# Eight of every 102 exponentials of cross-attention move from ScalarE to VectorE; one instruction checks a mask piece

### What does this kernel compute?

```python
scores = jnp.einsum('bhqd,bhkd->bhqk', q, k) / jnp.sqrt(jnp.float32(DEPTH))
scores = scores + mask * jnp.float32(-1000000000.0)
weights = jax.nn.softmax(scores, axis=-1)
ctx = jnp.einsum('bhqk,bhkd->bhqd', weights, v)
```

### Which lines change?

VectorE computes the exponentials of eight steps of each pair (steps 4, 17, 28, 41, 52, 65, 78 and 91), in eight instructions over 128 x 1,024 elements: scores to the bits of a power of two, exponent and mantissa taken apart, and a polynomial of the mantissa times the power. It writes to three buffers of its own. Its polynomial is off by a constant factor, which ScalarE's exponentials are given by a bias. Value batches pair the steps of ScalarE among themselves and those of VectorE among themselves; the latter are multiplied 13 steps after their second step's scores. A mask piece takes one instruction instead of two, and one piece follows each shared step.

```diff
+SERIES = (-0.21226471226050722, 20.58223504426413, 57.433040289120655, 188.4105833123986, 265.38778487217905)
+LEAD = 0.0018775766733948682
+TO_BITS = float(np.log2(np.e) * 2.0 ** 23)
+SHARED = 8
+SHARED_LAG = 13
...
+        self.shared = sorted(shared)
+        self.acts = [s for s in range(self.n) if s not in self.shared]
+        if causal:
+            self.batches = [[s for s in range(self.n) if self.steps[s][0][0] == kt] for kt in range(tiles)]
+            self.batches = [b for b in self.batches if b]
+        else:
+            self.batches = [self.acts[i:i + 2] for i in range(0, len(self.acts), 2)]
+            self.batches += [self.shared[i:i + 2] for i in range(0, len(self.shared), 2)]
         self.batch_of = {s: i for i, b in enumerate(self.batches) for s in b}
+        due = lambda p, b: p * self.n + b[-1] + (SHARED_LAG if b[-1] in self.shared else lag)
+        self.order = sorted(((due(p, b), p, i) for p in range(PAIRS) for i, b in enumerate(self.batches)))
+        self.counts = {(p, i): at + 1 for at, (_, p, i) in enumerate(self.order)}
+        self.ends = {}
+        for _, p, i in self.order:
+            for s in self.batches[i]:
+                for piece in self.steps[s]:
+                    first, _ = self.ends.get((p, piece[1]), (piece, None))
+                    self.ends[p, piece[1]] = (first, piece)
...
-CROSS = Plan("cross", NC_, 4, False)
+CROSS = Plan("cross", NC_, 4, False, [2 * (2 + round(6.1 * j)) + j % 2 for j in range(SHARED)])
...
             def scores(p, s):
                 k = p * pl.n + s
                 if k >= SLOTS:
-                    pe.wait_ge(exped, k - SLOTS + 1)
+                    before = divmod(k - SLOTS, pl.n)
+                    if before[1] in pl.shared:
+                        pe.wait_ge(sem(n + "_taken"), pl.shared_step(*before) + 1)
+                    else:
+                        pe.wait_ge(exped, pl.act_step(*before) + 1)
...
             def values(p, b):
                 steps = pl.batches[b]
-                pe.wait_ge(exped, p * pl.n + steps[-1] + 1)
+                if steps[-1] in pl.shared:
+                    pe.wait_ge(sem(n + "_shared"), pl.shared_step(p, steps[-1]) + 1)
+                else:
+                    pe.wait_ge(exped, pl.act_step(p, steps[-1]) + 1)
                 if b == 0 and p < 2:
                     pe.wait_ge(sem(n + "_ranged"), 2)
                 elif b == 0:
                     pe.wait_ge(evicted, p - 1)
                 for s in steps:
-                    for kt, x, q0, at in pl.steps[s]:
+                    for piece in pl.steps[s]:
+                        kt, x, q0, at = piece
                         for a in range(2):
                             row = 32 * quadrant(a, x)
-                            last = pe.matmul(ps[row:row + VW, 6 + p % 2, q0 - x * BANK:BANK], vx[n][:, 2 * p + a, kt, :],
-                                             ring[:, (p * pl.n + s) % RING, a * BANK + at:a * BANK + at + (x + 1) * BANK - q0],
-                                             start=kt == 0, stop=pl.causal or kt + 1 == pl.tiles, skip_group_check=True)
-                last.then_inc(valued, 1)
-
-            for k in range(PAIRS * pl.n + pl.lag):
+                            first, last = pl.ends[p, x]
+                            if s in pl.shared:
+                                weights = lane[pl.shared_step(p, s) % 3][:, a * BANK:(a + 1) * BANK]
+                            else:
+                                weights = ring[:, pl.act_step(p, s) % RING, a * BANK + at:a * BANK + at + (x + 1) * BANK - q0]
+                            ins = pe.matmul(ps[row:row + VW, 6 + p % 2, q0 - x * BANK:BANK], vx[n][:, 2 * p + a, kt, :],
+                                            weights, start=piece == first if not pl.causal else kt == 0,
+                                            stop=pl.causal or piece == last, skip_group_check=True)
+                ins.then_inc(valued, 1)
+
+            done = 0
+            for k in range(pl.order[-1][0] + 1):
                 p, s = divmod(k, pl.n)
                 if p < PAIRS:
                     if p == 1 and s == 0:
@@ -240,28 +289,51 @@
                         if n == "cross":
                             pe.wait_ge(sem("kfix_cross1"), 64)
                     scores(p, s)
-                if k >= pl.lag:
-                    p, s = divmod(k - pl.lag, pl.n)
-                    if s == pl.batches[pl.batch_of[s]][-1]:
-                        values(p, pl.batch_of[s])
+                while done < len(pl.order) and pl.order[done][0] == k:
+                    values(*pl.order[done][1:])
+                    done += 1
...
         def exponentials(act, pl):
             n = pl.name
             scored, exped, valued = sem(n + "_scored"), sem(n + "_exped"), sem(n + "_valued")
-            for k in range(PAIRS * pl.n):
-                m = pl.wide(k % pl.n)
-                if k >= RING:
-                    p, s = divmod(k - RING, pl.n)
-                    act.wait_ge(valued, p * len(pl.batches) + pl.batch_of[s] + 1)
-                act.wait_ge(scored, k + 1)
-                banks = ps[:, 2 * (k % SLOTS):2 * (k % SLOTS) + 2, 0:m]
-                act.activation(ring[:, k % RING, :].rearrange("p (a n) -> p a n", a=2)[:, :, 0:m], banks, ACT.Exp)\
-                    .then_inc(exped, 1)
+            for p in range(PAIRS):
+                for s in pl.acts:
+                    k, i, m = p * pl.n + s, pl.act_step(p, s), pl.wide(s)
+                    if i >= RING:
+                        before, r = divmod(i - RING, len(pl.acts))
+                        act.wait_ge(valued, pl.counts[before, pl.batch_of[pl.acts[r]]])
+                    act.wait_ge(scored, k + 1)
+                    banks = ps[:, 2 * (k % SLOTS):2 * (k % SLOTS) + 2, 0:m]
+                    out = ring[:, i % RING, :].rearrange("p (a n) -> p a n", a=2)[:, :, 0:m]
+                    if pl.shared:
+                        act.activation(out, banks, ACT.Exp, bias=lead[:, :]).then_inc(exped, 1)
+                    else:
+                        act.activation(out, banks, ACT.Exp).then_inc(exped, 1)
+
+        def exponential_dve(dve, ch, pl, p, s):
+            n = pl.name
+            k, i = p * pl.n + s, pl.shared_step(p, s)
+            out = lane[i % 3][:, :]
+            mantissa = bits.bitcast(F32)
+            dve.wait_ge(sem(n + "_scored"), k + 1)
+            dve.tensor_scalar(bits, flat[:, 2 * (k % SLOTS) * BANK:(2 * (k % SLOTS) + 2) * BANK], TO_BITS, -128.0 * 2.0 ** 23,
+                              ALU.mult, ALU.max).then_inc(sem(n + "_taken"), 1)
+            dve.wait_ge(sem(n + "_taken"), i + 1)
+            ch.link(dve.tensor_scalar(power, bits, 0x7F800000, 0x40000000, ALU.bitwise_and, ALU.bitwise_xor))
+            ch.link(dve.tensor_scalar(bits, bits, 0x007FFFFF, 0x3F800000, ALU.bitwise_and, ALU.bitwise_or))
+            if i >= 3:
+                before, r = divmod(i - 3, len(pl.shared))
+                dve.wait_ge(sem(n + "_valued"), pl.counts[before, pl.batch_of[pl.shared[r]]])
+            ch.link(dve.scalar_tensor_tensor(out=out, in0=mantissa, scalar=SERIES[0], in1=mantissa, op0=ALU.add, op1=ALU.mult))
+            for c in SERIES[1:-1]:
+                ch.link(dve.scalar_tensor_tensor(out=out, in0=out, scalar=c, in1=mantissa, op0=ALU.add, op1=ALU.mult))
+            dve.scalar_tensor_tensor(out=out, in0=out, scalar=SERIES[-1], in1=power.bitcast(F32), op0=ALU.add, op1=ALU.mult)\
+                .then_inc(sem(n + "_shared"), 1)
...
-            dve.wait_ge(sem(n + "_valued"), (p + 1) * len(pl.batches))
+            dve.wait_ge(sem(n + "_valued"), pl.summed(p))
...
                 c, m = MPIECES[i % MCOLS]
                 piece = mchk[i % 2][:, 0:m]
                 dve.wait_ge(sem(f"ld_mask{i % 2}"), 16 * (i // 2 + 1))
-                dve.tensor_tensor(piece, piece, row0[:, c:c + m], ALU.is_equal).then_inc(sem("compared"), 1)
-                dve.wait_ge(sem("compared"), i + 1)
-                dve.tensor_reduce(good[:, GOOD["mask_rows"] + i:GOOD["mask_rows"] + i + 1], piece, AX.X, ALU.add)\
+                dve.scalar_tensor_tensor(out=piece, in0=piece, scalar=1.0, in1=row0[:, c:c + m], op0=ALU.mult, op1=ALU.is_equal,
+                                         accum_out=good[:, GOOD["mask_rows"] + i:GOOD["mask_rows"] + i + 1])\
                     .then_inc(sem("checked"), 1)
 
             for p in range(PAIRS):
-                for i in range(p * MCOLS, (p + 1) * MCOLS):
-                    check_mask(i)
-                evict(dve, CROSS, p)
+                for j, s in enumerate(CROSS.shared):
+                    exponential_dve(dve, ch, CROSS, p, s)
+                    check_mask(p * MCOLS + j)
+                    if j == 0 and p >= 1:
+                        evict(dve, CROSS, p - 1)
+            evict(dve, CROSS, PAIRS - 1)
             dve.wait_ge(sem("checked"), MCOLS * PAIRS)
```

(85 more changed lines are left out.)

### Where does the old version spend its time?

The page is one execution under the profiler, slowest core; times in us unless marked ns, Lnnn a source line. Parts: engine busy times, 40 slices in busy tenths (PEclk is TensorE's granted clock), DMA queues, the critical chain, the costliest instruction groups (busy, mean ns, idle before and its releaser), DMA issues.

```text
span 1046.7 us, 14963 instructions
## 1 busy us (share of the span) xinstructions
PE 919.3 (88%) x6022; PEld 223.8 (21%) x6022; DVE 302.6 (29%) x450; ACT 860.6 (82%) x954; POOL 63.8 (6%) x108
## 2 busy tenths in 40 slices
PE   5889964999999999999999999999999999966996
PEld 2522221111111111111111111111111111114442
DVE  5646467041240032014003201400230050036455
ACT  3368723999999999999999999999999999941221
POOL 3012100010010000001000000100010010000000
PEclk9999975999999999999999999999999999977998
DMA  5743423732230042023003201410330041000900
GB/s 201 127 117 107 139 76 88 206 96 63 70 108 1 2 113 64 1 60 114 4 2 108 71 1 29 118 33 1 83 95 1 1 145 58 1 4 2 221 0 20
DMA packets 28268, 71.97 MB, mean 69 GB/s; under 512 B 9930, under 2 KB 13770, under 8 KB 26900
## 3 DMA queue, kind: packets, MB, share of 16 engines
q0 software_dynamic: 7872, 40.59, 13.1%
q1 hardware_dynamic: 15012, 25.99, 9.9%
q10 hardware_dynamic: 5312, 4.41, 1.4%
HBM read 58.41 MB, written 11.38 MB: 67 GB/s over the span
## 4 chain that ended last, share of the span: by engine, by line
ACT 52%; issue 19%; PE 17%; DVE 5%; DMA 4%; SPq 2%; DVEq 0%; ACTq 0%
ACT ring L258 52%; PE ps L230 5%; PE ps L809 4%; PE ps L214 3%; PE ps L820 2%; DVE dens L428 1%; DMA kst_self<-kscr_self 1%; PE ps L208 1%; DMA b_k<-in_b_k 1%; SPq L405 1%; SPq L278 1%; PE ps L446 1%; DVE xn L473 0%; PE ps L438 0%; DMA dens<-oev 0%
## 5 line engine op out<-in xcount | busy, mean ns | idle before, releaser
L258 ACT ACTIVATE ring<-ps 128x1024 f32<-128x1024 f32 x896 | 819.2, 1704 | 41.5 <-PE ps L214 41.4
L230 PE MATMUL ps<-ring,vx_cross 128*9 128x512 f32 x3264 | 428.1, 597 | 0.5 <-ACT ring L258 0.5
L214 PE MATMUL ps<-region_q,region_k 52*128 52x512 bf16 x1632 | 319.2, 389 | 65.5 <-DMA region_q<-sscr_cross 6.7
L214 PEld LDWEIGHTS ps<-region_q,region_k 52*128 52x128 bf16 x1632 | 78.2, 93 | 535.5 <-ACT ring L258 526.9
L267 DVE COPY oev<-ps 128x512 f32<-128x512 f32 x16 | 11.1, 692 | 511.1 <-PE ps L230 511.1
L1000 DVE TENSOR_TENSOR kst_self<-kst_self,region_m 128x801 f32<-128x801 f32 x32 | 31.8, 994 | 135.3 <-DMA kst_self<-in_mask 135.3
L230 PEld LDWEIGHTS ps<-ring,vx_cross 128*9 128x9 f32 x3264 | 48.6, 88 | 95.1 <-issue 92.0
L898 ACT ACTIVATE ring<-ps 128x512 f32<-128x512 f32 (+1 forms) x28 | 16.6, 597 | 52.9 <-PE ps L809 52.9
L809 PE MATMUL ps<-xT,region_m 128*128 128x512 f32 (+1 forms) x112 | 54.0, 607 | 1.3 <-DVE wT L1063 1.3
L230 PE MATMUL ps<-ring,vx_self 128*9 128x512 f32 (+3 forms) x384 | 55.0, 492 | 0.0
L722 POOL DMA_DIRECT2D kst_self<-in_mask x32 | 17.5, 548 | 570.6 <-DVE good L1002 570.6
(11 more groups left out here) (142 smaller groups left out, 345.6 us busy)
## 6 DMA issues: line engine op xcount, KB each, us to landing
kst_self<-in_mask POOLq DMA_DIRECT2D x32, 400.5 KB, 3.8
yn<-in_mask POOLq DMA_DIRECT2D x24, 400.5 KB, 6.4
kscr_cross<-region_k POOLq DMA_DIRECT2D x24, 204.0 KB, 3.4
region_k<-kscr_cross SPq DMA_DIRECT2D x16, 306.0 KB
kTscr<-region_m POOLq DMA_DIRECT2D x8, 408.0 KB, 4.6
region_k<-kscr_cross SPq DMA_DIRECT2D x16, 204.0 KB
region_m<-in_mask POOLq DMA_DIRECT2D x1, 3202.0 KB, 19.6
yn<-in_mask POOLq DMA_DIRECT2D x8, 398.5 KB, 3.6
```

What stands on the lines that cost most here:

```text
L214: last = pe.matmul(ps[:, 2 * (k % SLOTS) + a, at:at + m], kst[n][rows, (p % 2) * pl.width + kt * P:(p % 2) * pl.width + (kt + 1) * P], qs[ ...
L230: last = pe.matmul(ps[row:row + VW, 6 + p % 2, q0 - x * BANK:BANK], vx[n][:, 2 * p + a, kt, :], ring[:, (p * pl.n + s) % RING, a * BANK + ...
L258: act.activation(ring[:, k % RING, :].rearrange("p (a n) -> p a n", a=2)[:, :, 0:m], banks, ACT.Exp)\
```

### What were the times without the change?

| | before |
|---|---|
| median of three runs | 1046.71 us |
| the profiled execution's own time | 1048.46 us |
| its span | 1046.7 us |
| PE busy | 919.3 us (88%) |
| ACT busy | 860.6 us (82%) |
| DVE busy | 302.6 us (29%) |
| POOL busy | 63.8 us (6%) |
| chain that ended last, by engine | ACT 52%, issue 19%, PE 17%, DVE 5%, DMA 4% |

### What happened to the run time?

Run time went up by 5.6%.

The changed kernel takes 1106.62 us (median of four runs, 1099.93 to 1107.93) against 1046.43 us for the kernel before beside it: 1.056 times as long, 95% interval 1.0537 to 1.0584. The prediction was 1026 us with a range up to 1047 us: it forecast a gain and the kernel lost 60 us.

What follows compares the result with a forecast made beforehand. The prediction took ScalarE to set the pace in cross-attention: 1046.7 us, minus 58 for 64 steps taken off it, plus 28 for a stall, 3 for TensorE's restart and 6 for value batches, gives 1026 us, range 1010 to 1047.

Steps and rivals of the forecast that it cites:

- The step that failed: Cross-attention on ScalarE: each remaining exponential still costs about 0.91 us, so 94 steps a pair take 86 us.
- The stall at the start: Start of cross-attention: VectorE's wait for the mask's row holds up step 4, and ScalarE loses 28 us, once.
- its restart: After the halt at the start of cross-attention: TensorE restarts from a halt, some 3 us more.
- VectorE keeping up: Cross-attention: a shared step takes VectorE about 10.1 us, 81 us a pair with an eviction, against ScalarE's 86 us.
- the rival that the prediction named for a slower kernel: Cross-attention: bitwise integer passes at 1.23 us, VectorE sets the pace at 90 us a pair, 1052 us; slower had 0.14.
- TensorE's bursts: TensorE in cross-attention: two value batches sometimes follow each other; 6 us allowed in all for such stalls.

### Why was the prediction wrong?

**Main cause.** The exponentials that stay on ScalarE became dearer, because the change gives them a bias held in an SBUF column. Starts are 0.917 us apart in the kernel before and 0.999 us in the changed kernel wherever nothing disturbs them (532 of 587 distances between 300 and 900 us). Over 752 exponentials that is 62 us, more than the 58.7 us that leave with the 64 steps given to VectorE. Two runs show it from both sides: the changed kernel with the same bias as an immediate number takes 1052.4 us instead of 1106.6, and the kernel before with nothing but a column of zeros as bias takes 1116.8 us instead of 1048.5 us beside it, with starts 1.005 us apart.

**The step that failed** is the price of a ScalarE step after the change: it was taken over from before (94 steps a pair at 0.91 us, 86 us), though the diff changes that very instruction. So the sum had no term for it; it cost 62 us. The trace before held a hint: ScalarE's 128 x 512 instructions take 688 ns with a bias column (`region_m<-ps,b_k`) and 597 ns without (`ring<-ps`), though these two also differ in their function.

```profile
L864 ACT ACTIVATE region_m<-ps,b_k 128x512 f32<-128x512 f32 x12 | 8.2, 688 | 7.5 <-PE ps L751 7.4
...
L898 ACT ACTIVATE ring<-ps 128x512 f32<-128x512 f32 x26 | 15.4, 597 | 47.9 <-PE ps L809 47.9
```

The Trainium skill, "ScalarE: Activation LUTs", section "What ACT_TABLE_LOAD costs", says that each per-partition pointer operand of an ACTIVATE adds about 93 ns to the form with immediates. The runs agree: between back-to-back exponentials 88 ns in the kernel before (1.005 against 0.917 us) and 94 ns in the changed one (0.999 against 0.905), 91 ns between the two 512-column rows.

**It is not contention.** VectorE is busy about 80% of the stage and reads PSUM beside ScalarE, yet with the immediate bias exponentials that wait for nothing (533 of 628) are 0.905 us apart while VectorE works and 0.903 us while it is idle or reads PSUM; the kernel before has 0.917 us. And the column of zeros costs its 68 us in a kernel that has none of VectorE's new work.

**The stall at the start was right, its restart was put too high.** The prediction had ScalarE stand 28 us, because VectorE waits for the mask's first row before its first exponential, and lose some 3 more in TensorE's restart. Measured: a gap of 28.37 us and one of 1.24 us behind it; a third of 1.06 us lies ahead of the halt, where the kernel before loses 0.8 us as well. Moving the wait behind the first exponential took only 12 us off the changed kernel, 5 of them by an earlier start of the stage, since the first mask piece then held up the second one; with the first three pieces moved behind the load, 29.7 us went (1052.4 to 1022.6 us, both with the immediate bias).

**VectorE keeping up was right.** A shared step with its mask piece was put at 10.1 us; the first takes 224.60 - 214.71 = 9.9 us, and both bitwise passes on integers run at 0.69 us. So the rival that the prediction named for a slower kernel, integer passes at 1.23 us by which VectorE would set the pace at 1052 us, didn't come.

**TensorE's bursts were too small in the sum.** The allowance was 6 us for value batches that follow each other. In the changed kernel 17 us are left for them and whatever else disturbs the pace; with the cheaper exponential ScalarE's stage is 751 us, of which 752 x 0.905 = 681 are steps and 32 the stall, so 38 us are left. Moving the batches of VectorE's steps from 13 to 18 steps behind their scores took 16.4 us away (1022.6 to 1006.3 us) with the same instructions. That part is shown to be the batches' place; the rest isn't traced.

**Behind the stage 4.4 us weren't foreseen.** The last mask check now ends at 979.3 us, and with it released, the load of the last layer's weights is issued at 979.56 us, 3 us ahead of the last stores of the heads. VectorE waits 7.2 us for the sums of the exponentials (`dens`), which are stored and loaded again behind it (3.1 us before). In the kernel before that load went out at 858.77 us. Every kernel with VectorE's exponentials takes 123.6 to 124.7 us behind the stage, and the two without 119.2; but none of them has the load anywhere else, so its part in this is read from the traces alone. The 2.7 us by which the stage starts later aren't tied to the change, as kernels with the same code up to there start it between 173.5 and 181.0 us.

Put right, the sum is 1026 + 62 (exponential) + 11 (smaller disturbances) - 1 (restart) + 4 (behind the stage) + 3 (start) = 1105 us; 1106.6 were measured. The 11 us are what was left over in the trace, so the sum's agreement confirms no single term; the runs above do that for the exponential, the stall and part of the bursts. Without the column, without the stall and with the batches moved, the kernel takes 1006.3 us, 0.962 of the kernel before: the plan to share the exponentials was sound, and three details hid it.

### What carries over to other kernels?

When work is taken off the engine that sets the pace, first price every instruction that stays on it: a new operand on 752 of them outweighed the 64 that left. Look for a like pair of rows, with and without the operand, in the trace before, and hand constants over as immediates. And when an engine that ran beside the critical path gets a part in it, everything it waits for in its own order, here a mask load, comes onto the path; so does the place of each extra batch in TensorE's queue.

### What did the runs show of the hardware?

A bias in an SBUF column makes a ScalarE exponential on 128 x 1,024 elements dearer back to back, by 0.088 us with a column of zeros in the kernel before and by 0.094 us with the change's constant in the changed one. VectorE's bitwise passes over 128 x 1,024 int32 elements in SBUF take 0.694 us, its read of the same amount from PSUM and its two-input passes 1.225 us. A mask check as one instruction takes 0.99 us, with 0.08 us for reading the accumulator, where two took 2.0 us. Behind the changed kernel's halt of 28 us at the start of cross-attention TensorE's granted clock was 0.50 (1.2 GHz), where it had stood before the halt too, and a value batch took 1.90 us in place of 1.05; the clock was 0.99 in the window from 220 us on.
